# Identity products on TensorE at the start and in the first two heads' preparation of a gated delta-rule kernel

### What does this kernel compute?

```python
def step(S, inp):                       # one token of one head
    q_t, k_t, v_t, g_t, b_t = inp
    S = S * jnp.exp(g_t)[..., None]
    err = v_t - jnp.einsum('bhk,bhkv->bhv', k_t, S)
    S = S + b_t[..., None, None] * (k_t[..., None] * err[..., None, :])
    o_t = jnp.einsum('bhk,bhkv->bhv', q_t, S)
    return (S, o_t)

q = _short_conv(x @ q_w, q_conv_w)      # so too k and v; 4 taps, then silu
gk = -jnp.exp(A_log)[:, None] * softplus(x @ f_w1 @ f_w2 + dt_bias)
beta = sigmoid(x @ b_w)
o = scan(step, ...)
o = o * rsqrt(mean(o * o) + eps) * o_norm_w * sigmoid(x @ g_w1 @ g_w2 + g_b2)
x = layernorm(x + o @ o_w)
x = layernorm(x + experts(x))           # top 2 of 16, and a shared one
```

### Which lines change?

`P` is 128 and `ident` the 128x128 f32 identity. The results of the new products are overwritten before anything reads them.

```diff
+            pe.wait_ge(s_const, 1)
+            for _ in range(24):
+                mm(CH[:, 0:P], ident[:], ident[:])
             pe.wait_ge(s_ld, 16)
             for s in (L, F):
                 pe.wait_ge(s_x[s], 16)
...
+            def spin(k):
+
+                if k > 3:
+                    pe.wait_ge(s_bc, 1)
+                for _ in range(6):
+                    mm((LV[F] if k < 2 else TI[F] if k < 4 else CH)[:, 0:P], ident[:], ident[:])
+
...
             proj_f(0, L)
             proj(0, CK)
             proj_f(0, F)
+            spin(0)
             proj_g(0)
             proj(0, CV)
             level(1, 0, L)
+            spin(1)
             proj(0, CQ)
             level(2, 0, L)
+            spin(2)
             turn_qk(0, KL)
             turn_qk(0, KF)
             level(0, 0, F)
             turn_qk(0, QF)
             diag(0)
             level(1, 0, F)
+            spin(3)
             turn_v(0, L)
             turn_v(0, F)
             proj_f(1, L)
             level(3, 0, L)
+            spin(4)
             turn_nb(0)
             level(2, 0, F)
             proj(1, CK)
...
             level(4, 0, L)
             level(4, 0, F)
+            spin(5)
             level(5, 0, L)
             level(5, 0, F)
+            spin(6)
             level(6, 0, L)
             proj(1, CV)
             turn_k(0, L)
+            spin(7)
             level(1, 1, L)
             proj_g(1)
             level(6, 0, F)
+            spin(8)
             proj(1, CQ)
```

### Where does the old version spend its time?

One profiled execution on the slowest core, in us unless ns is written; L12 is line 12 of the kernel. 1 busy time (PEld: TensorE's weight loads), 2 busy tenths in 40 slices (PEclk: granted clock), 3 DMA queues, 4 the chain that ended last, 5 costly groups with the idle time before them and its releaser, 6 DMA issues.

```text
span 915.4 us, 19915 instructions; the slowest of 8 cores (897.7 to 915.4 us)
## 1 busy us (share of the span) xinstructions
PE 845.8 (92%) x6756; PEld 772.3 (84%) x6756; DVE 669.5 (73%) x1511; ACT 512.9 (56%) x1190; POOL 638.1 (70%) x932
## 2 busy tenths in 40 slices
PE   5677989999999999999999999999999898999995
PEld 3566979898989898989898989898989797889884
DVE  3547685969696969696969696969695867246996
ACT  2647474757575757575757575757564541224552
POOL 4377786878787878787878777777687575223874
PEclk9789999999999999999999999999999999799998
DMA  5103121313131303130313030303030111610300
GB/s 145 47 19 84 29 75 29 74 32 79 30 80 27 82 27 82 28 82 26 84 27 82 24 85 16 94 16 94 13 96 12 36 52 33 189 49 15 91 1 23
DMA packets 112371, 50.47 MB, mean 55 GB/s; under 512 B 53264, under 2 KB 107664, under 8 KB 112272
## 3 DMA queue, kind: packets, MB, share of 16 engines
q1 hardware_dynamic: 112272, 49.20, 20.7%
HBM read 37.06 MB, written 12.12 MB: 54 GB/s over the span
## 4 chain that ended last, share of the span: by engine, by line
PE 74%; DVE 11%; DMA 5%; issue 4%; POOL 4%; ACT 1%; SPq 0%; POOLq 0%; DVEq 0%; ACTq 0%
PE a L2043 26%; PE ch L2043 12%; PE lvF L2043 10%; PE tiL L2043 8%; PE lvL L2043 6%; PE tiF L2043 6%; DMA blk<-scr_A 2%; DVE pre L1332 2%; PE a L2130 2%; DMA scr_A<-NTK 2%; PE a L2151 1%; POOL NTK L650 1%; DMA const<-in_const 1%; DVE SL L1530 1%; POOL FL L653 1%
## 5 line engine op out<-in xcount | busy, mean ns | idle before, releaser
L650 POOL TENSOR_TENSOR NTK<-NTK,PB 128x256 f32<-128x256 f32 x192 | 125.9, 656 | 123.9 <-PE lvL L2043 74.8
L1332 DVE SCALAR_TENSOR_TENSOR pre<-a,const,pre 128x1023 f32<-128x1023 f32 (+1 forms) x144 | 157.5, 1094 | 15.9 <-ACT pre L890 14.6
L2043 PE MATMUL lvF<-FF,NTK 128*128 128x128 f32 (+3 forms) x896 | 121.1, 278 | 10.3 <-DVE NTK L1383 4.9
L2043 PEld LDWEIGHTS lvF<-FF,NTK 128*128 128x128 f32 (+3 forms) x896 | 107.9, 178 | 14.6 <-issue 9.1
L653 POOL TENSOR_TENSOR FF<-FF,PB 128x512 f32<-128x512 f32 x96 | 107.6, 1121 | 0.0
L2043 PE MATMUL lvL<-FL,NTK 128*128 128x64 f32 (+4 forms) x768 | 91.2, 262 | 5.8 <-POOL FL L653 4.7
L2043 PEld LDWEIGHTS lvL<-FL,NTK 128*128 128x128 f32 (+3 forms) x768 | 85.3, 179 | 9.0 <-issue 4.2
L1021 ACT COPY U<-ch 128x128 f32<-128x128 f32 x128 | 33.8, 264 | 99.9 <-PE ch L2043 99.3
L2043 PE MATMUL a<-xh,whh 128*128 128x512 f32 (+1 forms) x192 | 75.1, 391 | 1.6 <-DVE pre L1332 1.5
L2043 PE MATMUL a<-xh,whl 128*128 128x512 f32 (+1 forms) x192 | 70.6, 368 | 0.0
L2043 PE MATMUL a<-xl,whh 128*128 128x512 f32 (+1 forms) x192 | 70.3, 366 | 0.0
(11 more groups left out here) (334 smaller groups left out, 2478.8 us busy)
## 6 DMA issues: line engine op xcount, KB each, us to landing
wh<-in_heads SPq DMA_DIRECT2D x16, 512.0 KB, 4.0
scr_A<-NTK SPq DMA_DIRECT2D x32, 256.0 KB, 2.3
TM<-scr_T SPq DMA_DIRECT2D x16, 512.0 KB, 4.1
TT<-scr_TT SPq DMA_DIRECT2D x16, 512.0 KB, 5.4
soft<-in_experts SPq DMA_DIRECT2D x6, 384.0 KB, 3.4
ow<-in_o_w SPq DMA_DIRECT2D x16, 128.0 KB, 3.9
wh<-in_experts SPq DMA_DIRECT2D x3, 384.0 KB, 3.6
R<-in_xT SPq DMA_DIRECT2D x2, 512.0 KB, 9.1
```

Of the source, the lines that this page charges most:

```text
L650: nc.gpsimd.tensor_tensor(kl, kl, bcast(pl[:, :, 1:2], [P, C * HALF // n, n]), ALU.mult)
L1332: nc.vector.scalar_tensor_tensor(dst, src, w, dst, ALU.mult, ALU.add).then_inc(conv_done if back == HALO else conv_step, 1)
L2043: return nc.tensor.matmul(o, l, r, start=start, stop=stop)
```

### How long did it take before?

| | before |
|---|---|
| median of 3 runs | 913.62 us (908.1 to 916.47) |
| profiled execution: its own time | 917.16 us |
| profiled execution: span of the slowest core (core 1) | 915.4 us |
| spans of the 8 cores | 897.7 to 915.4 us |
| PE busy | 845.8 us, 92% of the span |
| DVE busy | 669.5 us, 73% |
| POOL busy | 638.1 us, 70% |
| ACT busy | 512.9 us, 56% |
| chain that ended last | PE 74%, DVE 11%, DMA 5%, issue 4%, POOL 4% |

### What was predicted before the run?

After 110 us TensorE was taken as busy nearly all the time at full clock, so changes before that carry to the end; gains and costs in the opening and head 0 sum to -3.2 us: 910.4 us, range 904.5 to 915.5.

### Did it help?

The edit cost 1.3% of the run time.

| | before | after |
|---|---|---|
| median | 914.17 us (908.1 to 916.47, 4 runs) | 925.61 us (920.38 to 926.57, 4 runs) |
| profiled execution: its own time | 917.16 us | 926.57 us |
| profiled execution: span of the slowest core | 915.4 us (core 1) | 924.8 us (core 5) |
| spans of the 8 cores, and their mean | 897.7 to 915.4, 905.1 us | 900.7 to 924.8, 914.4 us |
| PE busy | 845.8 us | 873.9 us |

The ratio is 1.0126, with a 95% interval of 1.008 to 1.0173: slower, by over 1% if the ratio is taken as it stands. The prediction was 910.4 us. In some executions of any of these kernels the cores of a die have a lower clock throughout and the time is some per cent longer; the ratios in this document leave these out and the medians do not, so a ratio can differ from the quotient of two medians.

The account below looks back on a forecast made before the run.

Parts of the forecast that it names:

- spin(1): Before head 0's Q projection, behind level 1: costs +2.6 us at half clock, -2.0 given back in Q projection and level 2.
- spin(2): In a 1.5 us wait before head 0's turns: keeps the clock for level 0 and the diagonal products, -2.0 us.
- The opening: First twelve passes: 24 products warm TensorE until const lands at 10.20 us; up to 3.0 saved, counted as -2.5 us.
- The V projection at full clock behind spin(0): Head 0, group in the gap before proj_g: may keep V's projection, about 3 us at half clock, at full: -1.4 us.
- spin(3) and spin(4): Head 0: the first delays turn_v on the path at full clock, +1.3 us; the second costs +0.5 us.
- spin(5) to spin(7): Head 0: fall mostly into the 3.63 us gap before level 6, costing +0.5 us.
- spin(8): Before a Q projection: costs 1.3 us, while that projection with its level saves about 1.5; net -0.2 us.
- the front is carried whole to the end: First 110 us: what is won or lost there stays about whole, as TensorE is then nearly always busy at full clock.
- The strongest way to slower: Clock drops as before, 2.6 us per path group, nothing behind faster: about +3 us, 917; 923 with a collision shifting steady heads.

### Why was the prediction wrong?

The kernel went from 914.17 to 925.61 us (ratio 1.0126) where 910.4 was forecast. The main cause that the runs show is one group on TensorE's path: spin(1), between level 1 of half L and the Q projection of head 0. It was to cost 0.6 us net. On TensorE's path it costs 2.1 us net, and in two comparisons it added 3 to 6 us to the time of the kernel:

- Added to the 24 products at the start, it took the ratio from 1.0043 (1.0009 to 1.0077) to 1.0079 (1.0042 to 1.0117). Added to the products, spin(0) and spin(2), it took the ratio from 1.0032 (0.9999 to 1.0065) to 1.0097 (1.0055 to 1.0139). In each pair the intervals overlap and the two kernels ran on different chips, but both pairs go the same way.
- Every kernel here that has spin(1) took 1.0069 to 1.0126 of the kernel before. The three that have the products without it took 1.0032 to 1.0043, the one with all six later groups among them (1.0032).
- The mean span of the 8 cores, over all executions behind these ratios, was above the kernel before by 0.6 us without and 6.1 us with it in the first pair, and by 2.3 and 6.1 us in the second. In the profiled executions of the first pair, head 0's preparation reached its copy into `nbt` 2.7 us later with it. Where the rest arises is not shown.

A good milestone is the copy that ScalarE makes into `nbt` once in each head's preparation. In the profiled execution of the changed kernel, that of head 1, the second, came at 107.6 instead of 102.2 us on the mean of the cores, where the prediction had about 3 us earlier. Two of its cores had a clock of 0.81 in this stretch; on the other six it came at 105.2 instead of 101.5 us, 3.7 us later.

Point by point, with means of the 8 cores of one profiled execution each (the figures of the whole change hold those two cores):

- The opening, forecast -2.5 us: the products do warm TensorE (twelve passes in 5.32 us on core 2, before 7.9), but the first real product behind them starts at 9.1 to 10.3 us, and on all cores `const` had landed by 8.8 (first real product at 8.1 us on the mean before, 9.5 after). The gain was 1.1 us. I had sized it on the one core with the latest load. (Its slow passes took 0.87 us each, 6.10 over seven, and not 0.86, which changes nothing.)
- The V projection at full clock behind spin(0), forecast -1.4: from its start to level 1 it took 7.6 instead of 8.1 us. Three cores took 6.6 us; on the others, core 2 among them, it still ran in part at half clock.
- spin(1), forecast +2.6 and given back -2.0: this is the step that failed. It cost 2.76 us at half clock. With this group added to the products at the start, the way from level 1 to the turns took 9.8 instead of 7.6 us, so net +2.1 and not +0.6. The products that it warms are few: the Q projection and one small level.
- spin(2), forecast -2.0: with only this group, spin(0) and the products, from the turns to level 1 of F took 8.3 instead of 9.6 us; in the whole change 9.2, against 9.6 before. In the first of these kernels the half clock went from level 0 to level 1 of F on two of the six cores whose level 0 now ran at full clock.
- spin(3) and spin(4), forecast +1.8: level 1 of F to `turn_nb` took 7.7 instead of 3.8 us, +3.9. With the nine groups alone, where that level ran at full clock on all cores, it took 6.1 us, +2.4; the rest is the half clock that the level and spin(3) had now.
- spin(5) to spin(7), forecast +0.5: from there to level 6 of F 23.6 instead of 22.6 us. spin(8), forecast -0.2: from level 6 to the first `x_` 6.4 instead of 5.5 us, +0.9 net.

The page TensorE: Matmul & The Clock Gate of the Trainium skill says in Part 1: The HAM clock gate that "the default state is throttled, and activity releases the throttle". The traces agree in direction, with level 0 of F at 1.15 us behind a wait that spin(2) filled to 0.35 us and 2.05 us without, but in the whole change the activity went into the path and the gap before the level stayed at 2.22 us.

The assumption that the front is carried whole to the end failed too. With the products alone the second copy came 1.3 us earlier and the ratio was 1.0043; with the products and the six later groups it came 3.6 us later and the ratio was 1.0032. What lies between is, at least in part, the load of the solved blocks, on which TensorE waits in some heads: at 4.1 us, issued in time, it costs nothing; where it took 6.0 to 6.6 us in the rows shown, TensorE idled 1.5 to 4.4 us and then worked at half clock. In the profiled execution of the changed kernel this wait was 1.7 to 4.4 us in the last head of four cores, and the last part became 3.8 us longer on the mean (5.3 on the six cores with the undisturbed clock), which in that execution is more than the front. Whether the change causes these waits or an execution has them by chance is not shown: the last part was 151.6 to 152.8 us on all cores with the groups alone, and with the products and either part of the groups. The page HBM Reference of the Trainium skill says under Specifications (TRN2) that the two cores of a domain share its bandwidth; no run here measures that share. Cores that load at the same time would explain the late landings, but that is argued and not shown, and cutting the expert loads to a twelfth left three last parts of 157.6 to 159.3 us, so the expert loads alone are not it. No run shows which core's transfers they are. Why the whole change costs more than its parts (1.0043 for the products, 1.0069 for the groups) stays open; their intervals would allow it.

The strongest way to slower that the prediction named was the clock falling as before with 2.6 us per group on the path. That is what happened in part. Its 917 us was too low: +3 us is two such groups less the opening's 2.5, while the prediction itself put four on the path (spin(1), spin(3), spin(4) and spin(8)), which at 2.6 us each less 2.5 would be about +8 us, and it left the late loads out. Its chance of 0.08 for slower by over 1% was far too small.

### What carries over to other kernels?

Idle-filling products belong in the wait itself: after the last product that the other engines' chain needs, not before or in front of one. Even there, the two groups that lay in waits moved head 0's copy 1.7 us forward and left the time where it was (1.0032 with them and the products at the start, 1.0043 with the products alone). Price each group by what TensorE does next: 12 passes are 1.5 us at full clock and 2.8 at half, and full clock saves at most half of the stretch that would have run at half clock (2.05 to 1.15 us for a level), so by this estimate a group on the path pays only if that stretch is longer than twice the group. Then look where the half clock goes, as it can reappear behind the next gap. And size a warm-up on all cores, since one that outlasts the first load delays the early cores.

### What did the runs show of the hardware?

In the profiled execution of the changed kernel, two cores of one die had a granted clock of 0.81 from 13 to 185 us, apart from the stretches at half clock, while the die's other two had no record of 0.81 there; those showed 0.81 from 873 to 901 and to 911 us. A 512 KB load (`TM`) whose usual time is 4.0 to 4.1 us took 5 to 7.4 us in some heads of every kernel here. With the products at the start alone, a wait of 1.5 us for it on one core was followed by 6.8 us at half clock: from its first product on the loaded blocks to the turns of V took 13.4 us there, and 10.1 us for the same products on a core that had waited 0.42 us, a loss of 3.3 us, twice the wait.
